# Expert layers of a mixture-of-experts block on tiles of 128 slots, with the tokens as the stationary operand and one table of sums

### What is the reference?

```python
x = x + layernorm(attn(layernorm(x)))           # windows of 512, 16 heads
x = x + layernorm(ffn(layernorm(x)))

def ffn(x):                                     # x: [S=2048, D=1024] on a core
    t = x * rsqrt(mean(x*x) + eps) * norm_scale
    logits = t @ gate_w + gate_b                # [S, 8]
    top_v, top_i = top_k(logits, 2)
    w = zeros(S, 8); w[s, top_i] = softmax(top_v)
    y = 0
    for e in range(8):
        h = t @ mlp1_w[e] + mlp1_b[e]           # [1024, 4096]
        g, l = min(h[::2], 7), clip(h[1::2], -7, 7)
        h = g * sigmoid(1.702 * g) * (l + 1)
        y += w[:, e] * (h @ mlp2_w[e] + mlp2_b[e])   # [2048, 1024]
    return x + y
```

### What was edited?

- The list is cut in 39 tiles of 128 slots of one expert each, instead of 23 blocks of 256. The tokens of a tile are the stationary operand of the up product, and 512 columns of weights stream by. h comes out with the tokens on the partitions and is transposed on TensorE (4 transposes for each of 4 units) before the down product.
- The up and down weights lie in tables of their own (4 units of 2.1 MB and 4 of 1.05 MB for an expert, single in SBUF). Their slots are fetched again as soon as the product that reads them is done; the up bias is now a row that is gathered to all 128 partitions (1 MB for half an expert).
- The lists (token and weight of each slot) come from 32 matmuls of one-hot matrices that VectorE builds. There is no scatter of tokens; each tile gathers its rows from the table of normed tokens, which the gate stage stores (bf16).
- The gate stage also stores the normed input (f32) to a second table, "zt". Each tile weighs its outputs and adds them to that table by an indirect DMA that adds in DRAM, one tile after the other. At the end a token tile is loaded once from it, normed, added and stored; this work is spread over three engines.
- The clearing of the old list (11.8 MB, early in the attention stage) is gone.

The diff, cut to its core. Functions of the kernel before that are replaced as a whole are shown above and left out here.

```diff
-B = 256
-NB = 23
+U = 4
+UW, DW = KC * 1024, 4 * D
+B = 128
+NB = 39
 assert NB == E + (2 * S - 1) // B
+NU = NB * U
...
+    wub_d = nc.dram_tensor("wub", [E * U * 128, UW], BF16)
+    wdb_d = nc.dram_tensor("wdb", [E * U * 128, DW], BF16)
+    t2_d = nc.dram_tensor("t2", [S, D], BF16)
+    zt_d = nc.dram_tensor("zt", [S + B, D], F32)
...
-        e.wait_ge(xs_st, 16 * 2 * NT)
-        for b in range(NB):
-            if b >= 2:
-                e.wait_ge(xT_mm, b - 1)
-            e.dma_start(out=xtm[b % 2][:, :].rearrange("p (i d) -> p i d", d=D),
-                        in_=xs_d[b * B:(b + 1) * B, :].rearrange("(i p) d -> p i d", p=128)).then_inc(xtm_in[b % 2], 16)
-            if b >= 1:
-                sp_store_y(e, b - 1)
-        sp_store_y(e, NB - 1)
-
         for tt in range(NT):
-            if tt % 3 == 0:
-                e.wait_ge(y2_mm, (NB - 1) * NP + min(tt // 3, NP - 1) + 1)
+            e.wait_ge(t2_ok, tt + 1)
+            e.dma_start(out=t2_d[tt * 128:(tt + 1) * 128, :], in_=t2r[tt % 2][:, :]).then_inc(t2_st[tt % 2], 16)
+            e.wait_ge(xn_ok, tt + 1)
+            e.dma_start(out=zt_d[tt * 128:(tt + 1) * 128, :], in_=xnr[tt % 2][:, :]).then_inc(xn_st[tt % 2], 16)
+
+        for tt in range(NT):
+            if tt % 4 == 0:
+                e.wait_ge(up_mm, (NB - 1) * U + tt // 4 + 1)
             e.dma_start(out=x1b[tt][:, :], in_=x1_d[tt * 128:(tt + 1) * 128, :]).then_inc(x1_in[tt // 4], 16)
+        e.wait_ge(zt_st, 16 * NB)
+        for tt in range(NZ):
+            e.dma_start(out=zin[tt][:, :], in_=zt_d[tt * 128:(tt + 1) * 128, :]).then_inc(z_in[tt], 16)
         for tt in range(NT):
             e.wait_ge(out_ok, tt + 1)
             e.dma_start(out=y_d[tt * 128:(tt + 1) * 128, :], in_=x1b[tt][:, :]).then_inc(out_st, 16)
+            if tt + NZ < NT:
+                e.dma_start(out=zin[tt][:, :], in_=zt_d[(tt + NZ) * 128:(tt + NZ + 1) * 128, :]).then_inc(z_in[tt], 16)
         e.wait_ge(out_st, 16 * NT)
 
-    def sp_store_y(e, b):
-        e.wait_ge(yev_ok, 4 * b + 4)
-        e.dma_start(out=ys_d[b * B:(b + 1) * B, :].rearrange("(i p) d -> p i d", p=128),
-                    in_=ysb[b % 2][:, :].rearrange("p (i d) -> p i d", d=D)).then_inc(y_st, 16)
...
     def pool_moe(e):
-        w_last, b2_last = e.to_reg(E * NP * 128 - 1), e.to_reg(E - 1)
-        e.wait_ge(xz_st, 16)
+        w_most, b1_most, b2_most = e.to_reg(E * U * 128 - 1), e.to_reg(2 * E - 1), e.to_reg(E - 1)
...
+        def fetch(dst, table, idx, most, done):
+            e.indirect_dma_start(out=dst, out_offset=None, in_=table[:, :], in_offset=bass.IndirectOffsetOnAxis(ap=idx, axis=0),
+                                 bounds_check=most, oob_is_err=False).then_inc(done, 16)
+
+        def tokens(b):
+            e.indirect_dma_start(out=xtm[b % 3][:, :], out_offset=None, in_=t2_d[:, :],
+                                 in_offset=bass.IndirectOffsetOnAxis(ap=gidx[:, b:b + 1], axis=0)).then_inc(xtm_in[b % 3], 16)
+
+        def add_rows(b):
+            e.wait_ge(yw_ok, b + 1)
+            if b >= 1:
+                e.wait_ge(zt_st, 16 * b)
+            e.indirect_dma_start(out=zt_d[:, :], out_offset=bass.IndirectOffsetOnAxis(ap=sidx[:, b:b + 1], axis=0),
+                                 in_=ysb[b % 2][:, :], in_offset=None, compute_op=OP.add).then_inc(zt_st, 16)
+
+        e.wait_ge(wbf_st[0], 32)
+        e.wait_ge(g_mm, NT)
+        e.wait_ge(xn_ok, NT)
+        for u in range(U):
+            e.dma_start(out=wdn[u][:, :], in_=wdb_d[u * 128:(u + 1) * 128, :]).then_inc(dn_in[u], 16)
+        for i in range(2):
+            e.wait_ge(t2_st[i], 8 * NT)
+            e.wait_ge(xn_st[i], 8 * NT)
+        for h in range(2):
+            e.dma_start(out=b1bc[:, h * 2048:(h + 1) * 2048],
+                        in_=b1_d[h:h + 1, :].broadcast_to([128, 2048])).then_inc(b1_in[h], 16)
+        e.dma_start(out=b2bc[:, :], in_=b2_d[0:1, :].broadcast_to([128, D])).then_inc(b2_in, 16)
+        for u in range(U):
+            if u == 2:
+                e.wait_ge(lst_mm, 1)
+            e.dma_start(out=wup[u][:, :], in_=wub_d[u * 128:(u + 1) * 128, :]).then_inc(up_in[u], 16)
+
         e.wait_ge(idx_ok, 1)
+        tokens(0)
+        tokens(1)
+        for b in range(NB):
+            nb = b + 1
+            if nb < NB:
+                if nb < E:
+                    e.wait_ge(wbf_st[nb], 32)
+            if b >= 1:
+                e.wait_ge(dn_mm, (b - 1) * U + 3)
+                fetch(wdn[2][:, :], wdb_d, widx[:, b * U + 2:b * U + 3], w_most, dn_in[2])
+            if b + 2 < NB:
+                if b >= 1:
+                    e.wait_ge(xT_mm, b)
+                tokens(b + 2)
+            if b >= 1:
+                e.wait_ge(dn_mm, (b - 1) * U + 4)
+                fetch(wdn[3][:, :], wdb_d, widx[:, b * U + 3:b * U + 4], w_most, dn_in[3])
+            if nb < NB:
+                e.wait_ge(up_mm, b * U + 1)
+                fetch(wup[0][:, :], wub_d, widx[:, nb * U:nb * U + 1], w_most, up_in[0])
+                e.wait_ge(up_mm, b * U + 2)
+                fetch(wup[1][:, :], wub_d, widx[:, nb * U + 1:nb * U + 2], w_most, up_in[1])
+                e.wait_ge(l_ok, b * U + 2)
+                fetch(b1bc[:, 0:2048], b1_d, b1i[:, 2 * nb:2 * nb + 1], b1_most, b1_in[0])
+            if b >= 1:
+                add_rows(b - 1)
+                e.wait_ge(ye_ok, b)
+                fetch(b2bc[:, :], b2_d, b2i[:, b:b + 1], b2_most, b2_in)
+            if nb < NB:
+                e.wait_ge(up_mm, b * U + 3)
+                fetch(wup[2][:, :], wub_d, widx[:, nb * U + 2:nb * U + 3], w_most, up_in[2])
+                e.wait_ge(dn_mm, b * U + 1)
+                fetch(wdn[0][:, :], wdb_d, widx[:, nb * U:nb * U + 1], w_most, dn_in[0])
+                e.wait_ge(up_mm, b * U + 4)
+                fetch(wup[3][:, :], wub_d, widx[:, nb * U + 3:nb * U + 4], w_most, up_in[3])
+                e.wait_ge(dn_mm, b * U + 2)
+                fetch(wdn[1][:, :], wdb_d, widx[:, nb * U + 1:nb * U + 2], w_most, dn_in[1])
+                e.wait_ge(l_ok, b * U + 4)
+                fetch(b1bc[:, 2048:4096], b1_d, b1i[:, 2 * nb + 1:2 * nb + 2], b1_most, b1_in[1])
+        add_rows(NB - 1)
+
         for tt in range(NT):
...
+            e.wait_ge(x1_in[tt // 4], 64)
+            e.wait_ge(zn_ok, tt + 1)
+            e.tensor_tensor(x1b[tt][:, :], x1b[tt][:, :], zin[tt % NZ][:, :], OP.add).then_inc(out_ok, 1)
 
...
-                pe_up(e, b, j)
-                if j >= 1:
-                    pe_down(e, b, j - 1)
-                elif b >= 1:
-                    pe_down(e, b - 1, NP - 1)
...
+        mm.then_inc(lst_mm, 1)
+
+        pe_xT(e, 0)
+        for n in range(NU + 2):
+            if n < NU:
+                pe_up(e, n)
+            if n >= 2:
+                pe_down(e, n - 2)
+            if 1 <= n <= NU:
+                pe_hT(e, n - 1)
+            if n % U == 1 and n // U + 1 < NB:
...
+    def pe_up(e, n):
+        b, u = divmod(n, U)
+        if u == 0:
+            e.wait_ge(tev_ok, turn_x(b) + 1)
+        e.wait_ge(up_in[u], 16 * (b + 1))
+        if n >= 2:
+            e.wait_ge(l_ok, n - 1)
+        for g in range(2):
             for kc in range(KC):
-                tr = e.transpose(pt[:, kc * 128:(kc + 1) * 128],
...
+                mm = e.matmul(psU[n % 2][:, g * 512:(g + 1) * 512], xfm[b % 2][:, kc * B:(kc + 1) * B],
+                              wup[u][:, kc * 1024 + g * 512:kc * 1024 + (g + 1) * 512], start=(kc == 0), stop=(kc == KC - 1))
+        mm.then_inc(up_mm, 1)
+
...
+    def pe_hT(e, m):
+        k = turn_h(m)
+        e.wait_ge(h_ok, m + 1)
+        if k >= 2:
+            e.wait_ge(tev_ok, k - 1)
+        for c in range(4):
+            tr = e.transpose(psV[k % 2][:, :].bitcast(BF16)[:, c * 128:(c + 1) * 128], ht[m % 2][:, c * 128:(c + 1) * 128], idb[:, :])
+        tr.then_inc(hT_mm, 1)
+
+    def pe_down(e, m):
+        b, u = divmod(m, U)
+        e.wait_ge(tev_ok, turn_h(m) + 1)
+        e.wait_ge(dn_in[u], 16 * (b + 1))
+        if u == 0 and b >= 1:
+            e.wait_ge(ye_ok, b)
+        for c in range(4):
+            for t in range(2):
+                mm = e.matmul(psY[:, t * 512:(t + 1) * 512], hf[m % 3][:, c * B:(c + 1) * B],
+                              wdn[u][:, c * D + t * 512:c * D + (t + 1) * 512],
+                              start=(u == 0 and c == 0), stop=(u == U - 1 and c == 3))
+        mm.then_inc(dn_mm, 1)
 
...
+            if tt >= 2:
+                e.wait_ge(t2_st[tt % 2], 16 * (tt // 2))
+            e.activation(t2r[tt % 2][:, :], qb[tt % 2][:, :], AF.Copy, scale=sm["ss"][:, tt:tt + 1]).then_inc(t2_ok, 1)
             e.wait_ge(qT_mm, tt + 1)
             if tt >= 2:
                 e.wait_ge(g_mm, tt - 1)
-            e.copy(qT[tt % 2][:, 512:1024], psY[(tt % 2) * 2 + 1][:, :]).then_inc(qTb_ok, 1)
+            e.copy(qT[tt % 2][:, 512:1024], psU[tt % 2][:, 512:1024]).then_inc(qTb_ok, 1)
+            if tt >= 2:
+                e.wait_ge(xn_st[tt % 2], 16 * (tt // 2))
```

(189 more changed lines are left out.)

337 lines of the change are left out of this document (117 added, 220 removed).

### What does the profiler show before the change?

The page is one execution under the profiler, slowest core; times in us unless marked ns, Lnnn a source line. Parts: engine busy times, 40 slices in busy tenths (PEclk is TensorE's granted clock), DMA queues, the critical chain, the costliest instruction groups (busy, mean ns, idle before and its releaser), DMA issues.

```text
span 2293.0 us, 32570 instructions; the slowest of 8 cores (2278.7 to 2293.0 us)
## 1 busy us (share of the span) xinstructions
PE 1669.9 (73%) x11034; PEld 1063.1 (46%) x11184; DVE 1067.2 (47%) x1818; ACT 616.5 (27%) x1280; POOL 315.2 (14%) x328
## 2 busy tenths in 40 slices
PE   0767788788788730039069999999999999999500
PEld 0223233233233210039057777777777777777300
DVE  6355566566556320133124444444444444444388
ACT  0144455555555520012011111111111111111121
POOL 2000000000000000000522222222222222222031
PEclk9899999999999775555579999999999999999855
DMA  9999999999999999999771361961816844111385
GB/s 236 189 135 111 127 146 133 116 144 141 117 123 135 130 133 150 162 136 112 187 253 29 109 206 29 314 230 37 278 29 236 307 170 138 36 29 47 128 294 182
DMA packets 103486, 340.90 MB, mean 149 GB/s; under 512 B 25776, under 2 KB 32288, under 8 KB 95136
## 3 DMA queue, kind: packets, MB, share of 16 engines
q0 software_dynamic: 69824, 239.54, 58.2%
q1 hardware_dynamic: 33504, 99.27, 14.1%
HBM read 582.90 MB, written 162.00 MB: 325 GB/s over the span
## 4 chain that ended last, share of the span: by engine, by line
PE 63%; DVE 14%; another core or an unknown queue 6%; DMA 5%; issue 5%; DVEq 4%; ACT 2%; ACTq 1%; POOL 0%; SPq 0%; POOLq 0%
PE psG L846 14%; PE psL L846 14%; PE psY L859 13%; DVE mxv L372 6%; PE psP L504 3%; PE psS L552 3%; PE psG L811 2%; DMA x<-xre 2%; PE psT L574 2%; PE psO L593 2%; PE psS L553 2%; PE psS L555 2%; DMA xres<-x 1%; PE psP L533 1%
## 5 line engine op out<-in xcount | busy, mean ns | idle before, releaser
L1064 DVE TENSOR_SCALAR tl<-psL,b1all 128x256 f32<-128x256 f32 x368 | 161.2, 479 | 506.8 <-PE psL L846 506.8
L846 PE MATMUL psG<-xfm,wsl 128*128 128x256 bf16 x2944 | 353.1, 273 | 12.4 <-ACT xfm L923 11.8
L846 PE MATMUL psL<-xfm,wsl 128*128 128x256 bf16 x2944 | 352.5, 273 | 0.0
L898 ACT ACTIVATE su<-psG,b1all 128x256 f32<-128x256 f32 x368 | 154.5, 471 | 721.7 <-PE psG L846 704.2
L859 PE MATMUL psY<-wsl,hb 128*128 128x512 bf16 x1379 | 327.8, 379 | 5.6 <-DVE hb L1070 0.7
L846 PEld LDWEIGHTS psG<-xfm,wsl 128*128 128x128 bf16 x2944 | 287.7, 98 | 80.6 <-issue 13.1
L372 DVE TENSOR_REDUCE mxv<-psS 128x1 f32<-128x768 f32 (+7 forms) x256 | 228.1, 891 | 192.7 <-PE psS L555 191.2
L846 PEld LDWEIGHTS psL<-xfm,wsl 128*128 128x128 bf16 x2944 | 288.7, 98 | 33.9
L467 ACT ACTIVATE attnT<-psT 128x512 bf16<-128x512 f32 x448 | 222.1, 507 | 299.4 <-PE psT L577 130.6
L753 POOL DMA_INDIRECT wsl<-wbf,widx x184 | 182.4, 991 | 692.9 <-PE psY L859 670.0
L859 PEld LDWEIGHTS psY<-wsl,hb 128*128 128x128 bf16 x1472 | 144.0, 98 | 135.5 <-issue 1.1
(11 more groups left out here) (173 smaller groups left out, 1596.1 us busy)
## 6 DMA issues: line engine op xcount, KB each, us to landing
wbf<-wpk POOLq DMA_DIRECT2D x16, 6144.0 KB, 555.8
ys<-ysb SPq DMA_DIRECT2D x23, 1024.0 KB
xs<-zer SPq DMA_DIRECT2D x1, 11776.0 KB, 86.5
xtm<-xs SPq DMA_DIRECT2D x23, 512.0 KB
xln<-x SPq DMA_DIRECT2D x16, 512.0 KB, 15.0
xre<-x SPq DMA_DIRECT2D x16, 512.0 KB, 14.9
x<-xre SPq DMA_DIRECT2D x16, 512.0 KB, 14.0
xres<-x SPq DMA_DIRECT2D x4, 2048.0 KB, 70.7
```

What stands on the lines that cost most here:

```text
L846: mm = e.matmul(ps[sl][:, hc * B:(hc + 1) * B], wsl[j][:, off + kc * 256 + hc * 128:off + kc * 256 + (hc + 1) * 128], xfm[b % 2][:, kc * B ...
L898: a = e.activation(su[n % 2][:, hc * B:(hc + 1) * B], psG[sl][:, hc * B:(hc + 1) * B], AF.Silu, bias=b1all[:, c:c + 1], scale=ALPHA)
L1064: e.tensor_scalar(l[:, hc * B:(hc + 1) * B], psL[sl][:, hc * B:(hc + 1) * B], b1all[:, c:c + 1], LIMIT, OP.add, OP.min)
```

### How fast was the old version?

| | before |
|---|---|
| time, median of 3 runs | 2318.02 us |
| span of the profiled execution, slowest core | 2293.0 us |
| TensorE busy | 1669.9 us (73%) |
| VectorE busy | 1067.2 us (47%) |
| ScalarE busy | 616.5 us (27%) |
| GpSimd busy | 315.2 us (14%) |
| moved by software-issued DMA | 239.54 MB |
| granted TensorE clock over the span | 0.876 |

### Faster or slower?

The kernel now needs 1.3% less time.

| | before | after |
|---|---|---|
| time, median | 2318.68 us | 2290.07 us |
| ratio, 95% interval | | 0.987 (0.9852 to 0.9888) |
| span of the profiled execution, slowest core | 2293.0 us | 2289.3 us |
| TensorE busy | 1669.9 us | 1611.0 us |
| GpSimd busy | 315.2 us | 590.5 us |

The change makes the kernel faster by 1.3%, where 5.5% were forecast. Runs disturbed on one die are left out of every ratio here.

A forecast was written before the change was run, and what follows sets the result against it. The prediction took TensorE to bound the expert stage and summed 2318 - 116 (TensorE's work) + 35 (changes of expert) - 15 (lists) + 40 (gate) - 70 (tail) = 2192 us; it forecast 2190 us, range 2125 to 2290.

The forecast's parts named there:

- TensorE's work: Expert stage: 39 tiles of 22.3 us, 870 us, replace 23 blocks of 42.9 us, 986 us; 116 us less.
- The changes of expert: Expert stage: 17 MB takes 49 us, slots freed and needed within about 45 us; 5 us for each of 7 changes, 35 us added.
- The gate: Gate stage: each step waits for stores through two buffers; sixteen steps of 7 to 8 us add 40 us.
- The lists: Gap before the experts, 70.6 us: token scatter goes, one-hot matrices, matmuls and longer list work come; 15 us less.
- The tail: After the experts, 141 us: about 17 MB instead of 25 MB, 52 us at 324 GB/s, 70 us with last sums and start; 70 us less.
- The rival: Expert stage: adding DMAs go one after the other, 30 us each, 1170 us for 39 tiles, kernel about 2457 us; chance 0.08 slower.

### Why was the prediction wrong?

The forecast was 2190 us in a range of 2125 to 2290; it came to 2290.07 us. The direction was right, the size was a quarter of the forecast.

**TensorE's work: right.** 116 us less were forecast, from blocks of 42.9 us and tiles of 22.3 us. A tile without a change of expert takes 22.06 us on five of the eight cores, 860 us for 39.

**The changes of expert: the step that failed.** The prediction put 5 us to each of seven changes, 35 us in all, for 17 MB at 352 GB/s in a window of about 45 us in which slots are freed and needed. The bytes were right (17.1 MB moved in one change), the rate too (374 GB/s at the peak), and the window was not. The prediction took a slot to be asked for again as soon as it is free. But the fetches are issued by one engine in one fixed order, and the first stood 10 us behind its slot (free at 1323.9, issued at 1334.1 us), most of that because the fetch ahead of it waited for a later product. The seven long tiles cost 103 us on the slowest core. This is the main cause of the small gain: with the same instructions, but no weights or biases moved at a change, the expert stage took 874.5 us instead of 988.7 (median of the cores), and the kernel 0.953 of the time before instead of 0.987.

What those 114 us consist of was measured from two sides, each by one edit of the changed kernel. With the same fetches in another order (the next tile's first unit ahead of this tile's last down units, the third ahead of the adding DMA, the second bias half ahead of the fourth unit) the stage was 59 us shorter; it was then 55 us above the stage without the bytes, 8 us for each change, near the 5 of the forecast. So the larger part of the miss is the order of issue. With the 2.1 MB of bias rows for each change left out, and the order as it was, the stage was 35 us shorter, though VectorE's 149 us of waits for bias rows had vanished. The wait named in the profile was that for the transfer that came last; taking the transfer away gave back what its bytes take and no more. The two edits were not made together, so 59 and 35 need not add. A part of the loss is TensorE at less than full clock after a wait: 5.30 to 5.82 us for 16 streams that take 3.62, at a granted clock of 0.89 and 0.83.

**A pace of single cores: not foreseen.** Two cores took 23.0 and 23.2 us for a tile instead of 22.06, 22 to 28 us in sum. One of them is the slowest core. Other runs had this pace on other cores, or on none; the cause is open. On the slowest core the stage missed its forecast by 94 us: 68 by the changes, 22 by this pace, 15 at the start and end of the stage, less 10 for the shorter tiles.

**The gate: the mechanism right, the size too small.** 40 us were forecast for steps that wait for stores through two buffers, from a landing time of 14 us for 512 KB in the kernel before. The stores of 256 KB on the chain took 15 to 27 us to land, and the stage grew by 55 us. With eight buffers instead of two it was 31 us shorter, but the lists and loads behind it 13 us longer: the DMA engines were full with the weights' conversion (busy share 1.00 to 1.02 in the windows of 25 us), and the stores came later instead.

**The lists: right.** For building the lists without the scatter of tokens 15 us less were forecast, and 21 measured. The stage now ends with a gather of tokens that lands 20 us after its issue, behind the weights' loads.

**The tail: near in size, by luck.** For loading, norming, adding and storing the output 70 us less were forecast, by bytes, and 59 measured. Bytes bound it neither after nor, for the most part, before: the chain of waits went through VectorE, at 7.22 us for a tile before (the DMA engines 0.60 to 0.70 busy from 2220 to 2280 us) and at 3.83 us after (16 tiles, 61 us). 2.17 of the 3.83 us are an instruction that works on one element for each partition.

**Up to the gate: not forecast.** The stage before the gate is 7 us longer, where no difference was forecast. The cause is open.

**The rival: did not come.** Had the adding DMAs, one after the other, taken 30 us each, the kernel would have been slower. With all of them in place and no expert's bytes, a tile took 22.06 us, so one of them takes no longer than that.

### What carries over to other kernels?

Smaller tiles need each weight for a shorter time (a tile took 22.06 us where a block took 42.9), so with single slots the same bytes must come in a shorter window: work out the window from the engine that issues the fetches, in its order, and not from the moment at which slots come free. Issue each fetch in the order in which the slots come free, and put nothing ahead of it that waits for a later event, such as an adding DMA behind another engine; here the order alone was worth 59 us in seven changes. When a profile names one transfer as the releaser at the end of a full queue, take it away before blaming it: the rest of the queue may end the wait almost as late.

### What did the runs show of the hardware?

GpSimd held VectorE up in the tail. In the kernel after, VectorE and then GpSimd, one token tile:

```profile
2243.43 2.17 DVE L1192 SCALAR_TENSOR_TENSOR fmr<-fmv,frr 128x1 f32<-128x1 f32 x1
```

```profile
2243.24 2.34 POOL L820 TENSOR_TENSOR x1b<-x1b,zin 128x1024 f32<-128x1024 f32 x1 [1.49 <-ACT zin L972]
```

The same VectorE instruction for the first token tile, 1.65 us ahead of GpSimd's first addition:

```profile
2226.27 0.16 DVE L1192 SCALAR_TENSOR_TENSOR fmr<-fmv,frr 128x1 f32<-128x1 f32 x1 [0.20 <-ACT frr L965]
```

An operation on 128x1 elements with two inputs in SBUF takes 2.17 us and ends with GpSimd's addition, which had begun 0.19 us earlier; with no addition running it takes 0.16 us, and the one-input operation of the same size just ahead of it takes 0.15 us. The 16 of them are busy for 30.6 us of a tail of 80. What the tail would gain without this was not tried. The Trainium skill, "SBUF — State Buffer", section "SBUF: two separate sides", says that VectorE with two SBUF inputs and GpSimd take a shared pair of ports as an exclusive lock for a whole instruction, and that the other blocks; by that rule, the trace agrees.

More buffers helped little where the DMA engines were full (busy share 1.00 to 1.02): with eight instead of two, the median landing of a 512 KB store went from 6.1 to 30.7 us, and of the 31 us that the gate stage gained 13 were lost behind it.
